# Value products of two chunks in every second slot, and two groups of loads issued earlier, in a gated cross-attention and expert kernel

**Profile.** One profiled execution on the slowest core, in us unless ns is written; L12 is line 12 of the kernel. 1 busy time (PEld: TensorE's weight loads), 2 busy tenths in 40 slices (PEclk: granted clock), 3 DMA queues, 4 the chain that ended last, 5 costly groups with the idle time before them and its releaser, 6 DMA issues.

```text
span 393.5 us, 8754 instructions
## 1 busy us (share of the span) xinstructions
PE 352.4 (90%) x2949; PEld 200.2 (51%) x2949; DVE 269.9 (69%) x638; ACT 222.6 (57%) x477; POOL 77.6 (20%) x112
## 2 busy tenths in 40 slices
PE   8245899878999899999999899989999999999785
PEld 3012334323655565555555555546555655657675
DVE  4449878948776887678776887688687964333443
ACT  3000667646666566656566666556665667773342
POOL 4725250304111401231120400240000000000000
PEclk9755899989999999999999999999999999999999
DMA  6563323831321034102511223102300000000000
GB/s 180 140 198 84 123 73 96 287 87 29 104 86 30 9 100 126 30 0 57 141 36 27 53 84 92 28 0 76 115 3 0 3 13 4 2 15 0 2 13 13
DMA packets 25636, 25.19 MB, mean 64 GB/s; under 512 B 3896, under 2 KB 21184, under 8 KB 25344
## 3 DMA queue, kind: packets, MB, share of 16 engines
q1 hardware_dynamic: 25168, 24.54, 22.1%
q10 hardware_dynamic: 432, 0.20, 0.2%
HBM read 17.25 MB, written 7.47 MB: 63 GB/s over the span
## 4 chain that ended last, share of the span: by engine, by line
PE 68%; DVE 11%; SPq 5%; issue 5%; DMA 5%; POOL 2%; ACT 2%; DVEq 0%; ACTq 0%; POOLq 0%
PE bank L674 14%; PE ffn_bank L774 12%; PE ffn_bank L756 10%; PE st_bank L652 8%; PE mx_bank L605 5%; PE mx_bank L756 4%; SPq L384 4%; DVE row_max L1017 3%; DVE acc L1126 2%; PE st_bank L774 2%; DVE xn L1005 2%; PE bank L571 2%; PE bank L695 2%; DMA ctx_sb<-in_ctxT 2%; PE bank L578 1%
## 5 line engine op out<-in xcount | busy, mean ns | idle before, releaser
L890 ACT ACTIVATE probs<-st_bank 128x512 f32<-128x512 f32 x256 | 139.4, 600 | 43.1 <-PE st_bank L652 43.1
L1017 DVE TENSOR_REDUCE row_max<-mx_bank 128x2 f32<-128x1024 f32 x107 | 130.8, 1222 | 43.9 <-PE mx_bank L605 43.4
L674 PE MATMUL bank<-probs,v_sb 128*32 128x256 f32 x1024 | 82.0, 392 | 0.0
L774 PEld LDWEIGHTS ffn_bank<-w_sb,h_sb 128*128 128x128 f32 x400 | 48.4, 191 | 22.6 <-issue 14.0
L774 PE MATMUL ffn_bank<-w_sb,h_sb 128*128 128x128 f32 x400 | 57.7, 287 | 1.7 <-DVE acc L1126 1.6
L932 ACT ACTIVATE h_sb<-ffn_bank,b_sb 128x256 f32<-128x256 f32 x90 | 37.8, 471 | 30.3 <-PE ffn_bank L756 30.3
L499 POOL TENSOR_TENSOR rstd<-var_eps,minus_half 128x2 f32<-128x2 f32 x16 | 11.2, 701 | 215.4 <-DVE var_eps L998 215.4
L652 PE MATMUL st_bank<-q_stack,k_stack 50*128 50x256 bf16 x512 | 52.4, 275 | 1.3 <-ACT probs L890 0.7
L756 PE MATMUL ffn_bank<-xn2T,w_sb 128*128 128x256 f32 x180 | 50.9, 405 | 0.0
L605 PE MATMUL mx_bank<-k_stack,q_stack 48*128 48x512 bf16 x214 | 42.4, 387 | 8.0 <-DVE row_max L1017 6.5
L756 PEld LDWEIGHTS ffn_bank<-xn2T,w_sb 128*128 128x128 f32 x180 | 30.5, 189 | 20.9 <-issue 18.5
(11 more groups left out here) (111 smaller groups left out, 344.8 us busy)
## 6 DMA issues: line engine op xcount, KB each, us to landing
k_scratch<-k_parts SPq DMA_DIRECT2D x16, 256.0 KB, 3.2
k_stack<-k_scratch SPq DMA_DIRECT2D x32, 128.0 KB, 2.5
ctx_sb<-in_ctxT SPq DMA_DIRECT2D x8, 256.0 KB, 2.8
q_scratch<-q_parts SPq DMA_DIRECT2D x16, 128.0 KB, 2.4
k_stack<-k_scratch SPq DMA_DIRECT2D x32, 64.0 KB, 2.6
q_stack<-q_scratch SPq DMA_DIRECT2D x32, 64.0 KB, 1.9
w_sb<-in_w SPq DMA_DIRECT2D x2, 1024.0 KB
mask_all<-in_mask SPq DMA_DIRECT2D x2, 512.0 KB, 6.2
```

Of the source, the lines that this page charges most:

```text
L674: mm = pe.matmul(av_bank[VW * jj:VW * (jj + 1), (g % 2) * S:(g % 2 + 1) * S], v_sb[b.par][:, ch, 4 * g + jj, :], probs[:, g % 2, unit, jj ...
L774: mm = pe.matmul(target[:, k * P:(k + 1) * P], h_sb[:, x_ % 4, ch, t * P:(t + 1) * P], w2_sb[:, x_, ch, :], start=(ch == 0), stop=(ch == H ...
L890: act.activation(probs[:, g % 2, u % 4, j, :], st_bank[:, j, :], ACT.Exp, scale=SCALE).then_inc(probs_ready, 1)
L1017: dve.tensor_reduce(row_max[:, qt, :, i], source[:, :, :], AX_X, ALU.max).then_inc(mx_read, 1)
```

**Starting point.**

| what | value |
|---|---|
| time, median of 3 runs | 397.1 us (394.94 to 399.16) |
| the profiled execution: its own time / span in the profile | 395.67 us / 393.5 us |
| PE (TensorE) busy | 352.4 us, 90% |
| DVE (VectorE) busy | 269.9 us, 69% |
| ACT (ScalarE) busy | 222.6 us, 57% |
| POOL (GpSimd) busy | 77.6 us, 20% |
| DMA, mean over the span | 64 GB/s |
| chain that ended last: PE / DVE / SyncE's DMA issues / DMA | 68% / 11% / 5% / 5% |

**Computes.**

```python
def attention(query, key, value, mask, W_Q, W_K, W_V, W_O):      # 16 heads of 8
    Q, K, V = (split_heads(t @ W.T) for t, W in ((query, W_Q), (key, W_K), (value, W_V)))
    scores = einsum('bhqd,bhkd->bhqk', Q, K) / sqrt(8.)
    attn = softmax(where(mask, -inf, scores), axis=-1)            # nan -> 0
    out = einsum('bhqk,bhkd->bhqd', attn, V)
    return merge_heads(out) @ W_O.T

def experts(x, Wg, W1, b1, W2, b2):                               # 8 experts, top 2
    topk_p, topk_i = top_k(softmax(x @ Wg), 2)
    # y(token) = sum over its two experts e of p_e * (relu(x @ W1[e] + b1[e]) @ W2[e] + b2[e])

x = x + tanh(g_xattn) * attention(layernorm(x), ctx, ctx, mask, W_Q, W_K, W_V, W_O)
x = x + tanh(g_ffn) * experts(layernorm(x), Wg, W1, b1, W2, b2)
```

**Patch.** Three things are moved; no operation is added or left out. The context of batch 1 is issued before the first step of the pipeline, ahead of the gates, rather than after it. The expert weights (six transfers, two of them of 1 MB) are issued before the split parts of batch 2 are written to DRAM, rather than after these were read back. The value products of two context chunks stand in each even slot, and none in the odd ones; the expert layers keep their slots.

```diff
@@ SyncE, before its first step
             sp.dma_start(x_all[:, QT:2 * QT, :], x_tiles[:, QT:2 * QT, :]).then_inc(x_second_in, 16)
+            load_ctx(Batch(0, 1))
             sp.dma_start(gates_sb[:, :], gates).then_inc(gates_in, 16)
@@ SyncE, step
                 if b:
                     max_rows(b, 1)
+                if b and b.first:
+                    for dst, src in ((wo_sb[:, :], woT), (wg_sb[:, :], wg), (w1_sb[:, :, :], w1),
+                                     (b1_sb[:, :, :], b1), (w2_sb[:, :, :, :], w2), (b2_sb[:, :], b2)):
+                        sp.dma_start(dst, src).then_inc(ffn_in, 16)
                 if p:
                     write_scratch(p)
...
                 if p and p.first:
                     read_stacks(p, 1)
-                if b and b.first:
-                    for dst, src in ((wo_sb[:, :], woT), (wg_sb[:, :], wg), (w1_sb[:, :, :], w1),
-                                     (b1_sb[:, :, :], b1), (w2_sb[:, :, :, :], w2), (b2_sb[:, :], b2)):
-                        sp.dma_start(dst, src).then_inc(ffn_in, 16)
                 if d:
                     store(d)
 
             first_step(step)
-            load_ctx(Batch(0, 1))
             sp.dma_start(wv_sb[:, :], wvT).then_inc(wv_in, 16)
@@ TensorE, step
-                        if slot < 4 and c:
+                        if slot % 2 == 0 and slot < 4 and c:
                             values(c, 3, slot)
-                        if slot >= 4 and b:
+                            values(c, 3, slot + 1)
+                        if slot % 2 == 0 and slot >= 4 and b:
                             values(b, slot // 4 - 1, slot % 4)
+                            values(b, slot // 4 - 1, slot % 4 + 1)
```

**Estimate beforehand.** The prediction took TensorE to bound the kernel from the second batch on. From 397.1 us it took 7 for the pairs and 3.5 for the loads, giving 386.6, say 387 us, range 381 to 395.

**After the run.** New time over old: 0.9881, so faster.

The changed kernel took 391.91 us (median of 6 runs, 390.61 to 394.19) where the kernel before took 398.25 us (6 runs, 394.94 to 399.24): a ratio of 0.9881, 95% interval 0.9846 to 0.9915, so about 4.7 us faster by the ratio and 6.3 us between the medians; the forecast was a gain of 10. Ratios leave out executions more than 1.5% above the fastest of their kernel, and they are not the quotients of the medians beside them. The profiled one of the kernel before, 395.67 us, is at the short end of its kernel's, and that of the changed kernel, 393.61 us, at the long end of its own: these two traces show 2 to 3.4 us of gain, less than the medians do.

What follows compares the result with a forecast made beforehand.

Steps and rivals of the forecast that it cites:

- the first term, the pairs: TensorE's value products, two chunks in a row: 64 x 0.14 = 9 us saved, of which 7 us counted.
- TensorE bounds the loop, and a pair saves 0.14 us: Loop from the second batch on: TensorE busy 35.7 of 37 us; two chunks take about 1.0 us for 1.14.
- Nearly all 64 pairs stand where TensorE bounds: Value products in the loop: 64 x 0.14 = 9 us, 7 counted, since some slots have other limits.
- The loads give 3.5 us: Batch 3's context behind 2 MB of expert weights: issuing these some 15 us earlier removes TensorE's wait, 3.5 us.
- The strongest way to slower: Odd slots, about 1.6 us: TensorE waits for VectorE, 0.2 us lost per pair, 408 us; slower by over 1% given 0.09.
- The sum: Whole kernel: 397.1 - 7 (pairs) - 3.5 (loads) = 386.6, say 387 us.

**Why the prediction was right in direction and its gain about twice too large.**

The change made the kernel faster, 398.25 to 391.91 us with a ratio of 0.9881, mainly because value products of two chunks in a row take TensorE 1.00 us instead of twice 0.57 us; with that a full step of the loop took 41.68 us instead of 42.64, in every kernel with pairs. The forecast was 387 us, a gain of 10 us: 7 from the pairs and 3.5 from the loads. It failed in the size of the first term, the pairs, which measured about half.

**TensorE bounds the loop, and a pair saves 0.14 us: right.** In the loop TensorE was busy for 35.5 of 37 us after the change as well, and a pair of slots became 0.14 us shorter in the chain that ended last. The Trainium skill, TensorEngine Tiling (Array Packing), section "Key Properties", says that a change of tiling mode drains TensorE. The trace fits that: two chunks on four column strips, with nothing between them, take 1.00 us where two separate ones took 1.14. No run here tells a drain from other costs that a separate group of products may have.

**Nearly all 64 pairs stand where TensorE bounds, so 64 times 0.14 us, less a little for other limits, is 7 us: wrong, and the step that failed.** With the pairs alone and no load moved the kernel took 395.36 against 398.54 us, ratio 0.9905: some 3.8 us by the ratio, half of the 7. Two limits took much of the rest. First, eleven of the 64 pairs lie where no expert layer runs, and together they lost time. There a slot without value products took 1.07 us, its exponentials 1.09 us and a hand-over, so TensorE waited for ScalarE (2.5 us in all, 0.7 before), and two slots took 3.52 us where single chunks took 3.16. With single chunks in those eleven places TensorE reached the end of the second batch's step, at 105.13 us in the changed kernel, 2.2 us earlier. Second, a full step behind that point saved 0.96 us and not 8 x 0.14 = 1.12: seven pairs saved 0.13 to 0.14 us each, and the eighth nothing, since TensorE's wait for VectorE's maximum grew there from 0.51 to 1.07 us. The last two steps so measured saved 0.42 and 0.19 us. The step in which the loop goes from its first round to its second took anything from 0.2 us less to 1.6 us more than before; why stays open.

**The loads give 3.5 us: near in size, by other steps than said.** With the loads moved and the value products left one chunk a slot the kernel took 394.87 against 398.54 us, ratio 0.9933, some 2.7 us by the ratio. The forecast took the longest wait for a context, 3.6 us, for that of batch 3. It was batch 1's, in a stretch where GpSimd and the queue set the pace; batch 3's wait was 2.08 us. It went, and with it a fall of the clock behind it (a granted clock of 0.66 in the mean of 82 to 87 us before, 1.00 after). Against that, TensorE finished its first work earlier in the changed kernel and sat idle for 4.0 us ahead of the first scores. The granted clock fell from 1.00 to 0.50 (1.2 GHz) in that gap, stayed there until about 52.5 us, and cost 3.1 us: with idle products, whose results nobody reads, in the gap, the next stretch took 10.63 instead of 13.73 us. Those products also held the scores up by 1.3 us, so 1.8 us of it could be had. The forecast had no term for the clock. With the second context alone put back behind the first step the kernel took 392.79 us, within 1 us of the changed kernel, and the clock fell in that trace too, after a gap of 1.84 us; whether the earlier context gains or loses by itself stays open.

**The strongest way to slower, uneven slots that run into VectorE: half seen.** The short slots did run into VectorE, mostly at one place in a step, and TensorE's waits for its maxima grew from 6.5 to 10.4 us in all. That took the saving of one pair in a full step, and the other pairs beside expert layers gained. The pairs that lost time lie where no expert layer fills the odd slots, and there the wait was mostly for ScalarE.

**The sum.** The ratios of the pairs alone (0.9905) and of the loads alone (0.9933) would make 0.9838 together; both gave 0.9881. Each of these has an interval of 0.003 to 0.005 either way, so the times don't show whether the two gains hinder each other. In the traces the place is seen: the gains of the loads and the losses of the pairs without expert layers lie in the same first steps, and at the end of the second batch's step the changed kernel stood level with the kernel before (105.13 for 105.12 us), in a long execution of the one and a short execution of the other. The 3.4 us that its trace gained from there to the end are the pairs' saving beside expert layers. With both losses mended, by single chunks where no experts run and idle products ahead of the scores, that step ended at 101.43 us and the kernel took 389.49 us, ratio 0.9807 (0.9751 to 0.9862, which still overlaps the change's own interval from 0.9846).

**What to carry to other kernels.**

A saving per slot is worth its count only where the same engine bounds all those slots: multiply it step by step, and look at the first and last rounds of a pipeline, where partner work is missing and a shortened slot runs into the next engine. Before a wait in a list of totals is priced, find each of its occurrences in the timeline. A load that lets TensorE finish early ahead of a wait that does not move may only lengthen an idle gap; here the clock fell in it, and 3.1 us were lost behind it.

**What the runs showed of the hardware that was not expected.**

A dip of the clock was longer than the gap of TensorE in which it began. With the pairs alone 2.99 us of waiting were followed by 10 us at 0.50 in the profiled execution, one of the longer ones; in the kernel before 2.08 us of waiting at the same place were followed by a granted clock of 0.66 in the mean of 82 to 87 us, and of 1.00 after that. In the changed kernel a gap of 4.0 us was followed by some 12 us at 0.50.

The marks are the products of routing weights and second bias, one at the end of each step from about 105 us on. The step between the third and the fourth of them holds the passage from the loop's first round to its second. VectorE stood idle there with nothing to wait for that the profile shows, 2.08 us in the kernel before, 2.49 us in the changed one and 3.09 us with single chunks without experts, and TensorE then waited for the row maxima (0.84, 1.38 and 1.98 us). VectorE's timeline of these three:

```profile
192.20 0.49 DVE L992 BATCH_NORM_STATS2 ln_stats<-x_all 128x6 f32 x2 [2.08 <-issue]
```
```profile
191.27 0.49 DVE L994 BATCH_NORM_STATS2 ln_stats<-x_all 128x6 f32 x2 [2.49 <-issue]
```
```profile
189.71 0.49 DVE L994 BATCH_NORM_STATS2 ln_stats<-x_all 128x6 f32 x2 [3.09 <-issue]
```

That step took 43.65 to 45.48 us in the kernels with pairs, where their other full steps took 41.68, and 43.85 and 44.03 us in the two without. One transfer of instructions (DMA queue q14) falls into VectorE's idle time in each of these three traces, within half a microsecond of 190.0, 189.0 and 187.0 us; whether VectorE waited for it isn't shown, as such transfers also lie 2.5 to 3.5 us ahead of it and behind it. Why the passage differs from kernel to kernel wasn't tried and stays open.
